# Three decay banks, one C bank, four hand-written engine orders, routing by chunk in PSUM, and unread matmuls in TensorE's waits

## The chip, the cores and the metric

One Trainium2 chip, all 8 NeuronCores. Four cores share a batch row: each computes the whole state-space part and the first expert layer for its row, then attention queries and the second expert layer for its own quarter of the tokens. The metric is device time in microseconds (us) of the slowest core. Engines: PE (TensorE), DVE (VectorE), ACT (ScalarE), POOL (GpSimd), SP (SyncE, which issues most DMAs).

## What is computed

Two sequences of 1024 tokens, width 128. In short:

```python
x = x + mamba(layernorm(x))       # 4 layers
x = x + moe(layernorm(x))         # all 1024 tokens on each core
x = x + attention(layernorm(x))   # random features, sine and cosine
x = x + moe(layernorm(x))         # own 256 tokens
# one mamba layer
h = rms(x, norm_w);  xi, z = split(h @ W_in.T)
xc = silu(conv_b + sum(xp[:, k:k+L] * conv_w[:, k] for k in range(4)))
delta, B, C = split(xc @ W_x.T);  delta = softplus(delta @ W_dt.T + b_dt)
s[t] = exp(delta[t] * A) * s[t-1] + (delta[t] * xc[t]) * B[t]   # 16 states
y = (s * C).sum(states) + D * xc;  x = x + (y * silu(z)) @ W_out.T
# one expert layer: 8 experts, top 2 of the softmax of x @ w_router,
# w1 (128x512), gelu, w2 (512x128), summed with the two weights
```

## The kernel before

**State-space part.** Channels lie on partitions (256 channels are 2 halves), tokens along the free dimension in chunks `kk` of T = 512. 4 layers of 2 chunks are 8 chunks, `kk` = 0 to 7, with 16 states `n` each, so 128 state steps. In one step ACT makes the decays `m_a_ps` of both halves (`decay`, L1237, into two PSUM banks, each free again when its scan is done), POOL makes `m_bx` = u * B (L1424, up to 5 ahead; B's rows come by broadcast DMA), DVE scans both halves into `m_h` (L1330), and the product with C goes to DVE (L1341, 10 of 16 states, C spread by PE into one of two banks `m_c_ps`, L1135) or POOL (L1435, 6 states). PE adds each product into `m_y_ps` (L1123, two matmuls by the identity). The skip term D * xc is a matmul by a diagonal (L1115) that starts each sum.

**The next chunk's preparation** is laid among the steps of this one, at steps set by `WHEN_PE`, `WHEN_ACT` and `WHEN_DVE`: root mean square (`ms` L179, `rstd` L194 and L196, twelve small POOL operations from L204, `spread` L186, `hn` L1282), four-tap convolution (L1072), `sg` and `xc` (L1185, L1187, L1288), `bc` (L1086), `parts` (L1202 to L1207), `dt` (L1094), softplus (`softplus` L1211, L1213; `log1p` L1216; POOL's `lost` L1399 to L1403; DVE `s1` L1298 and `delta` L1303, `u` L1305), `z` (L1079, L1191, L1293). The chunk before is closed by `gate` (L1311), `out` (L1102) and `residual` (L1317). Every engine runs its list in order, with semaphore waits.

**Later stages.** A norm is mean, centre, square, variance, an inverse root (`inverse_root`: seed and three Newton rounds on DVE, 11 small operations), spread and scale. An expert step (`g`, an expert on 512 tokens) is `hidden` (12 matmuls), gelu and rounding on ACT, the remainder `f_gl` on POOL (L522), `output` (12 matmuls) and a weighted addition on DVE. Routing (`ffn_vector`, L557 to L584) is some twenty small DVE operations; it ran for all 1024 tokens at once, after both chunks' router logits, before step 2's output. `split_weights` rounds an expert's weights and makes their remainder on DVE (L533, L539). In attention PE, ACT, DVE and POOL work through 8 key blocks and 4 query groups; `mask_kv` (L844) must end before a query matmul.

Of the kernel before, what the change touches and what calls it, by code (L numbers as in the profile page):

```python
# [47 lines left out]
C_BANKS = 2  # L48
# [8 lines left out]
FOLD_AT = 6  # L57
ROOT_AT = 4
LOW_AT = 11
LOST_AT = 13  # L60

POOL_N = (1, 4, 6, 8, 10, 12)
# [3 lines left out]
SUMS_WHEN = {1: (0,), 3: (2,), 4: (1,), 5: (3,), 6: (5,), 7: (4,), 8: (7,), 9: (6,), 10: (9,), 11: (8,),  # L66
             12: (11,), 13: (10,), 14: (13,), 15: (12, 14), 16: (15,)}
SUMS_FIRST = (0, 3, 4, 9, 10)


WHEN_PE = {1: (("out",),), 2: (("ms",),), 4: (("spread",),), 5: (("conv", 1, 0), ("conv", 1, 1)),
           6: (("conv", 0, 0),), 7: (("conv", 0, 1),), 9: (("bc",),), 10: (("dt",),), 14: (("z",),)}
WHEN_ACT = {2: (("sq",),), 7: (("sg", 1),), 8: (("sg", 0),), 9: (("parts",),), 11: (("softplus",),),
            12: (("log1p",),), 13: (("diag",),), 15: (("zth",),)}
WHEN_DVE = {0: ("gate",), 1: ("residual",), 2: ("rstd",), 4: ("hn",), 7: ("xc1",), 8: ("xc0",), 13: ("s1",),
            14: ("delta",), 15: ("z",)}
NEXT = ("out", "gate", "residual")


EARLY_PE = {3: "mean", 6: "var", 9: "spread"}  # L80
EARLY_ACT = {5: "square", 8: "weights0", 10: "weights1", 12: "tokens"}
EARLY_DVE = {2: "merge", 4: "center", 7: "root", 10: "scale", 12: "rest0", 14: "rest1"}

CONSTS = 5
# [106 lines left out]
def root_seed(dve, step, done, e, y, ps, scale=1.0, eps=EPS):  # L191


    dve.tensor_scalar(e, ps, scale, eps, ALU.mult, ALU.add).then_inc(step, 1)  # L194
# [4 lines left out]
def root_rounds(pool, step, done, e, t, y):

    at = done + 2
    for i in range(RSQRT_ROUNDS):
# [1663 lines left out]
```

## Time and profile before

| | |
|---|---|
| median of 2 runs | 845.17 us (840.13 to 850.2) |
| the profiled execution's own time | 847.43 us |
| its span, slowest core (7) | 845.6 us |
| spans of the eight cores | 821.8 to 845.6 us |
| PE / DVE / ACT / POOL busy | 84% / 74% / 49% / 70% |
| matmuls recorded | 1970 |

The time is the span and some 1.8 us around it. Busy shares are means over stages with different limits; the state-space part is about 570 us of the span, the first expert layer about 125, attention with its norms about 60, the second expert layer about 30. "PEclk" is the share of the full clock that TensorE was granted.

### The profile page before, as it was taken

Reading aid. Unit: us, or ns where it says so; the run is one execution under the profiler, and the core shown is the slowest. Engines: PE = TensorE matmul, PEld = TensorE weight load, DVE = VectorE, ACT = ScalarE, POOL = GpSimd, SP = SyncE. Lnnn points to the kernel's source line nnn. Section 1 sums busy time; section 2 is a strip of 40 time slices with the busy share of each in tenths; the row PEclk is TensorE's granted clock in tenths of the full one; section 3 lists DMA queues with packets and bytes.
Section 4 is the critical chain, followed back from the end, with each engine's and each line's share of the span. In section 5 each row is a group of like instructions: output and inputs, shape, how many; then the busy total and the mean of one; then the engine's idle time right before and its main releaser. Section 6 shows DMA issues by size and latency. Waiting matters only on the chain.

```text
span 845.6 us, 6828 instructions; the slowest of 8 cores (821.8 to 845.6 us)
## 1 busy us (share of the span) xinstructions
PE 714.2 (84%) x1970; PEld 368.3 (44%) x1970; DVE 629.8 (74%) x698; ACT 417.0 (49%) x670; POOL 590.4 (70%) x351
## 2 busy tenths in 40 slices
PE   4669788979978797898889789898789599989878
PEld 2224333323433342343344234333347377767867
DVE  3088598489769958875986898599965868758455
ACT  1544633363463436346334634634344377728556
POOL 1289688687978778796887879789833389831136
PEclk7968877868897987788779798778777699999669
DMA  5242353243415134332633224253010010000000
GB/s 145 64 114 99 53 116 78 83 85 48 146 55 133 55 100 75 84 106 58 116 72 97 74 58 141 54 100 99 26 50 1 26 50 26 1 26 1 1 1 7
DMA packets 31561, 57.59 MB, mean 68 GB/s; under 512 B 4876, under 2 KB 6284, under 8 KB 31524
## 3 DMA queue, kind: packets, MB, share of 16 engines
q1 hardware_dynamic: 30660, 55.90, 26.6%
q10 hardware_dynamic: 864, 1.26, 0.5%
q8 instruction: 16, 0.26, 0.1%
q14 instruction: 21, 0.17, 0.1%
HBM read 56.49 MB, written 0.66 MB: 68 GB/s over the span
## 4 chain that ended last, share of the span: by engine, by line
PE 55%; DVE 24%; issue 10%; ACT 9%; DMA 1%; POOL 1%; DVEq 0%; SPq 0%; POOLq 0%; ACTq 0%
PE m_y_ps L1123 16%; DVE m_h L1330 12%; PE banks L1072 8%; PE f_y_ps L425 3%; PE banks L1102 3%; PE f_y_ps L422 2%; DVE m_pd L1341 2%; PE f_y_ps L429 2%; ACT m_a_ps L1237 2%; PE f_h_ps L403 2%; PE f_h_ps L404 2%; PE f_h_ps L405 2%; PE m_c_ps L1135 2%; PE banks L1086 2%; PE a_kv_ps L720 2%
## 5 line engine op out<-in xcount | busy, mean ns | idle before, releaser
L1424 POOL TENSOR_TENSOR m_bx<-m_u,m_bb 128x1024 f32<-128x1024 f32 x128 | 298.4, 2356 | 23.0 <-DVE m_u L1305 23.0
L1237 ACT ACTIVATE m_a_ps<-m_delta,m_aneg 128x512 f32<-128x512 f32 x256 | 173.6, 687 | 215.7 <-DVE m_h L1330 215.5
L1123 PE MATMUL m_y_ps<-m_pd,ident 128*128 128x512 f32 x320 | 188.7, 720 | 0.0
L1330 DVE TENSOR_TENSOR_SCAN m_h<-m_a_ps,m_carry,m_bx 128x512 f32<-128x512 f32 x128 | 157.0, 1268 | 23.8 <-ACT m_a_ps L1237 23.4
L1330 DVE TENSOR_TENSOR_SCAN m_h<-m_a_ps,m_bx 128x512 f32<-128x512 f32 x128 | 149.2, 1207 | 33.9 <-ACT m_a_ps L1237 33.1
L522 POOL TENSOR_TENSOR f_gl<-f_g,f_gh 128x1024 fp32r<-128x1024 f32 (+1 forms) x48 | 102.1, 2141 | 51.7 <-ACT f_gh L502 51.2
L1435 POOL TENSOR_TENSOR m_pq<-m_h,m_cc 128x1024 f32<-128x1024 f32 x48 | 113.8, 2372 | 10.7 <-DVE m_h L1330 6.2
L1123 PE MATMUL m_y_ps<-m_pq,ident 128*128 128x512 f32 x192 | 111.5, 711 | 0.0
L1123 PEld LDWEIGHTS m_y_ps<-m_pd,ident 128*128 128x128 f32 x320 | 68.1, 225 | 86.9 <-issue 85.0
L1135 PE MATMUL m_c_ps<-m_bc,m_bc_sel 64*128 64x512 f32 x80 | 44.1, 553 | 66.9 <-DVE m_pd L1341 66.6
L1341 DVE TENSOR_TENSOR m_pd<-m_h,m_c_ps 128x1024 f32<-128x1024 f32 x80 | 97.7, 1221 | 2.8
L1072 PE MATMUL banks<-m_hn,m_weff 128*128 128x512 f32 x128 | 72.1, 706 | 11.9 <-DVE m_hn L1282 6.0
L1135 PEld LDWEIGHTS m_c_ps<-m_bc,m_bc_sel 64*128 64x128 f32 x80 | 16.3, 205 | 133.8 <-DVE m_pd L1341 102.0
L497 ACT ACTIVATE f_g<-f_h_ps,f_bias 128x512 f32<-128x512 f32 (+1 forms) x96 | 54.3, 610 | 39.1 <-PE f_h_ps L405 38.9
L1123 PEld LDWEIGHTS m_y_ps<-m_pq,ident 128*128 128x128 f32 x192 | 42.3, 228 | 55.0 <-issue 54.0
L1393 POOL TENSOR_TENSOR m_bc<-m_raw,m_hi 64x512 fp32r<-64x512 f32 x8 | 10.1, 1262 | 60.8 <-ACT m_hi L1207 60.8
L1072 PEld LDWEIGHTS banks<-m_hn,m_weff 128*128 128x128 f32 x128 | 27.0, 221 | 45.1 <-issue 37.8
L502 ACT ACTIVATE f_gh<-f_g 128x1024 fp32r<-128x1024 f32 (+1 forms) x48 | 44.0, 918 | 1.5
L1079 PE MATMUL banks<-m_hn,m_wp 128*128 128x512 f32 x32 | 29.8, 1086 | 11.2 <-DVE m_dd L1298 11.2
L403 PE MATMUL f_h_ps<-f_xh,f_wh 128*128 128x512 f32 (+1 forms) x96 | 37.3, 389 | 0.6 <-ACT f_g L497 0.3
L425 PE MATMUL f_y_ps<-f_gh,f_wl 128*128 128x512 f32 (+1 forms) x96 | 37.1, 397 | 0.0
L422 PE MATMUL f_y_ps<-f_gh,f_wh 128*128 128x512 f32 (+1 forms) x96 | 35.5, 378 | 1.1 <-DVE f_part L597 1.1
(202 smaller groups left out, 975.9 us busy)
## 6 DMA issues: line engine op xcount, KB each, us to landing
m_bb<-rows SPq DMA_DIRECT2D x128, 256.0 KB, 4.9
m_cc<-rows SPq DMA_DIRECT2D x48, 256.0 KB, 6.3
f_w<-in_ew SPq DMA_DIRECT2D x8, 512.0 KB, 3.5
m_cw<-in_cw SPq DMA_DIRECT2D x3, 512.0 KB, 7.9
m_wp<-in_wp SPq DMA_DIRECT2D x3, 386.5 KB, 4.5
a_w<-in_aw SPq DMA_DIRECT2D x1, 538.0 KB, 3.8
x<-in_x SPq DMA_DIRECT2D x2, 256.0 KB, 5.5
m_cw<-in_cw ACTq DMA_DIRECT2D x1, 512.0 KB, 9.2
```

What stands on the lines that cost most here:

```text
L403: pe.matmul(h_ps, f.wh[ex][:, rows], f.xh[:, cols], start=True, stop=False)
L425: pe.matmul(y_ps, f.wl[ex][:, rows[b]], gh[:, b, :], start=False, stop=False)
L497: act.activation(f.g[:, g % 2, b, 0:e.width], f.h_ps[b][:, 0:e.width], ACT.Gelu_apprx_tanh, bias=f.bias[:, ex * BIAS + b:ex * BIAS + b + 1 ...
L522: pool.tensor_tensor(f.gl[:, g % 2, b, 0:e.width], f.g[:, g % 2, b, 0:e.width], f.gh[:, g % 2, b, 0:e.width].bitcast(F32), ALU.subtract).t ...
L1072: mm = pe.matmul(bank[h], m.weff[:, tap, h * P:(h + 1) * P], m.hn[:, c * T + tap:c * T + tap + T], start=(tap == 0), stop=(tap == TAPS - 1))
L1123: mm = pe.matmul(y_ps[:, h, :], k.ident[:], p[:, h, :], start=False, stop=(at == STATES))
L1135: pe.matmul(c_ps[:, i % C_BANKS, :], m.bc_sel[:, STATES + n:STATES + n + 1].broadcast_to([BC_ROWS, P]), m.bc[:, kk % CHUNKS, :], start=Tru ...
L1237: act.activation(a_ps[:, h, :], m.delta[:, kk % CHUNKS, h, :], ACT.Exp, scale=m.aneg[:, h * STATES + n:h * STATES + n + 1]).then_inc(s.a, 1)
L1330: dve.tensor_tensor_scan(m.h[:, g % H_RING, h, :], a_ps[:, h, :], m.bx[:, g % BX_RING, h, :], 0.0 if first else m.carry[:, h, n:n + 1], AL ...
L1341: dve.tensor_tensor(m.pd[:, i % PD_RING], m.h[:, g % H_RING], cb, ALU.mult).then_inc(s.pd, 1)
L1424: pool.tensor_tensor(m.bx[:, g % BX_RING], m.u[:, kk % CHUNKS], bb, ALU.mult).then_inc(s.bx, 1)
L1435: pool.tensor_tensor(m.pq[:, i % PP_RING], m.h[:, g % H_RING], cb, ALU.mult).then_inc(s.pp, 1)
```

## The change

It moves, adds and removes the following.

- `C_BANKS` 2 to 1, new `A_BANKS` = 3: half-step i's decay now waits for scan i-3 instead of i-2. The spread of C for a product waits for the product before it. DVE takes 11 of 16 products, POOL 5.
- The four `WHEN_*` tables give way to `PE_ORDER`, `ACT_ORDER`, `DVE_ORDER`, `POOL_ORDER`.
- `u` goes from DVE to POOL (not for chunk 0); two POOL passes of `lost` go to ACT (`up`, `kept`); `s1` (now `floor`) writes PSUM.
- The diagonal matmuls go; ACT writes D * xc straight into `m_y_ps` after the gate (`skip`), and PE's sums are added to it.
- Inverse roots: one input operation on DVE, then one `pow` on POOL.
- Opening: each chunk's centring and variance alone, fold and `lost` on DVE, fewer DMAs waited for, three unread matmuls.
- First expert layer: four experts' first-chunk steps lead; routing runs per chunk, its working tiles in PSUM, chunk 0's started inside the last state-space chunk.
- Unread matmuls (`busy`) in attention, the last norm and the second expert layer; `mask_kv` after the last reduction.

```diff
-C_BANKS = 2
+C_BANKS = 1
+A_BANKS = 3
-POOL_N = (1, 4, 6, 8, 10, 12)
+POOL_N = (1, 5, 7, 9, 12)
...
+def root_power(pool, step, r, k, e, y, n):
-    at = done + 2
-    for i in range(RSQRT_ROUNDS):
...
+    pool.wait_ge(step, ROOT_STEPS * r + 1)
+    pool.tensor_tensor(y, e, k.minus_half[:, 0:n], ALU.pow).then_inc(step, 1)
...
+            self.order[0:2 * AHEAD] = [(ex, t) for t in range(2) for ex in range(AHEAD)]
...
+def busy(pe, f, ps, times):
+    for _ in range(times):
+        pe.matmul(ps, f.wh[0][:, 0:P], f.wh[0][:, 0:T], start=True, stop=True)
...
+            self.ex = ex
+        self.p, self.p2, self.eq0, self.eq1, self.chosen, self.wt, self.wr1 = (
+            work_tile(work, i, self.blocks) for i in range(1, 8))
...
-MASK_AT = TB + 1
+MASK_AT = TB + GROUPS - 1
...
+        if u >= PER_CHUNK:
+            busy(pe, f, a.ps[0][:], 2 if u < TB else 1)
+    busy(pe, f, a.ps[0][:], 5)
     pe.wait_ge(s.od, 1)
...
         if at == 1:
-            wait(pe, s.gate, kk)
-            pe.wait_ge(s.diag, kk // CHUNKS + 1)
-            pe.wait_ge(s.xc, HALVES * (kk + 1))
-            for h in range(HALVES):
-                mm = pe.matmul(y_ps[:, h, :], m.dg[:, h, :], m.xc[:, kk % CHUNKS, h, :], start=True, stop=False)
-            mm.then_inc(s.dsum, 1)
+            pe.wait_ge(s.skip, kk + 1)
...
+            act.activation(m.up[:], m.ey[:], ACT.Copy, bias=1.0).then_inc(s.up, 1)
+        elif piece == "kept":
...
+            act.activation(m.dd[:], m.up[:], ACT.Copy, bias=1.0, scale=-1.0).then_inc(s.kept, 1)
...
+        i = HALVES * g + h
+        wait(act, s.h, i - A_BANKS + 1)
+        act.activation(a_ps[:, i % A_BANKS, :], m.delta[:, kk % CHUNKS, h, :], ACT.Exp,
+                       scale=m.aneg[:, h * STATES + n:h * STATES + n + 1]).then_inc(s.a, 1)
...
+            mm = act.activation(y_ps[:, h, :], m.xc[:, c, h, :], ACT.Copy, scale=m.dc[:, kk // CHUNKS % 2, h:h + 1])
+        mm.then_inc(s.skip, 1)
...
+            if kk:
+                pool.wait_ge(s.delta, kk + 1)
+                pool.tensor_tensor(m.u[:, c], m.delta[:, c], m.xc[:, c], ALU.mult).then_inc(s.u, 1)
...
+            weights_rest(dve, e1, f, 0)
+            weights_rest(dve, e1, f, 1)
+            last_gate()
+            routes[0].first()
+            last_residual()
             merge(1)
+            routes[0].second()
...
```

PE's order in the middle of a chunk, from the next chunk's convolution (L1072) to its `dt` (L1094), before. `m_pd` and `m_pq` rows are sums, `m_c_ps` rows spreads of C:

```order
L1072 MATMUL banks<-m_hn,m_weff 128x512 x4
L1123 MATMUL m_y_ps<-m_pd,ident 128x512 x2
L1135 MATMUL m_c_ps<-m_bc,m_bc_sel 128x512
L1072 MATMUL banks<-m_hn,m_weff 128x512 x2
L1123 MATMUL m_y_ps<-m_pd,ident 128x512 x2
L1072 MATMUL banks<-m_hn,m_weff 128x512 x2
L1123 MATMUL m_y_ps<-m_pq,ident 128x512 x2
L1135 MATMUL m_c_ps<-m_bc,m_bc_sel 128x512
L1123 MATMUL m_y_ps<-m_pd,ident 128x512 x2
L1123 MATMUL m_y_ps<-m_pq,ident 128x512 x2
L1086 MATMUL banks<-m_xc,m_wp 128x512 x2
L1135 MATMUL m_c_ps<-m_bc,m_bc_sel 128x512
```

The same place now (L1141 is the convolution, L1155 `bc`, L1163 `dt`, L1207 a spread of C, L1194 a sum):

```order
L1141 MATMUL banks<-m_hn,m_weff 128x512 x6
L1194 MATMUL m_y_ps<-m_pd,ident 128x512 x2
L1207 MATMUL m_c_ps<-m_bc,m_bc_sel 128x512
L1141 MATMUL banks<-m_hn,m_weff 128x512 x2
L1194 MATMUL m_y_ps<-m_pq,ident 128x512 x2
L1155 MATMUL banks<-m_xc,m_wp 128x512 x2
L1207 MATMUL m_c_ps<-m_bc,m_bc_sel 128x512
L1163 MATMUL banks<-m_dtr,m_wdt 128x512 x2
L1194 MATMUL m_y_ps<-m_pd,ident 128x512 x2
L1207 MATMUL m_c_ps<-m_bc,m_bc_sel 128x512
L1194 MATMUL m_y_ps<-m_pq,ident 128x512 x2
```

One sum stands between the last tap pair and `bc` instead of three, and `dt` follows one spread after it.

ACT's order from the second `sg` to the next decays after `log1p`, before (L1202 to L1207 are `parts`, L1211 and L1213 softplus, L1216 its logarithm with a table load on each side):

```order
L1185 ACTIVATE m_sg<-banks,m_hcb 128x512 [waits m_xc_ps,m_delta,m_hcb]
L1187 ACTIVATE m_sg<-m_sg 128x512 [waits m_sg]
L1237 ACTIVATE m_a_ps<-m_delta,m_aneg 128x512 [waits m_h] x2
L1202 ACTIVATE m_dtr<-banks 64x512 [waits m_bcp_ps]
L1206 ACTIVATE m_raw<-banks 64x512 [waits m_bc,m_rows]
L1207 ACTIVATE m_hi<-banks 32x512
L1237 ACTIVATE m_a_ps<-m_delta,m_aneg 128x512 [waits m_h] x4
L1211 ACTIVATE m_sg<-banks 128x1024 [waits m_d_ps]
L1213 ACTIVATE m_ey<-m_sg 128x1024 [waits m_ab]
L1237 ACTIVATE m_a_ps<-m_delta,m_aneg 128x512 [waits m_h] x2
```

And now:

```order
L1256 ACTIVATE m_sg<-banks,m_hcb 128x512 [waits m_xc_ps,m_delta,m_hcb]
L1258 ACTIVATE m_sg<-m_sg 128x512 [waits m_sg]
L1309 ACTIVATE m_a_ps<-m_delta,m_aneg 128x512 [waits m_h] x2
L1265 ACTIVATE m_dtr<-banks 64x512 [waits m_bcp_ps]
L1269 ACTIVATE m_raw<-banks 64x512 [waits m_bc,m_rows]
L1270 ACTIVATE m_hi<-banks 32x512
L1309 ACTIVATE m_a_ps<-m_delta,m_aneg 128x512 [waits m_h] x2
L1274 ACTIVATE m_sg<-banks 128x1024 [waits m_d_ps]
L1276 ACTIVATE m_ey<-m_sg 128x1024 [waits m_ab]
L1278 ACTIVATE m_sg<-m_ey 128x1024 [waits m_ey]
```

`parts` stands behind state 10's decays instead of state 9's (before, `sg` stood behind 8's, now behind 9's), and softplus follows one step after it instead of two.

## Rows read from the trace of the kernel before

**Rows 1.** Cores: span, mean granted clock of TensorE.
```profile
core 2: 821.8 us, clock 0.879
core 7: 845.6 us, clock 0.815
```

**Rows 2.** Busy us by stretch: length, PE, PEld, DVE, ACT, POOL, PEclk, DMA.
```profile
337.00:410.00 73.00, 63.55 (x125) 26.20 (x123) 56.48 (x53) 34.93 (x61) 58.47 (x38) 0.77 0.32 80
...
632.00:673.00 41.00, 30.67 (x116) 22.68 (x115) 28.53 (x49) 17.05 (x22) 18.84 (x9) 0.70 0.04 13
673.00:757.00 84.00, 80.67 (x336) 59.88 (x335) 60.76 (x65) 56.33 (x74) 62.22 (x24) 0.99 0.08 26
...
806.00:818.00 12.00, 7.99 (x35) 7.47 (x35) 6.72 (x31) 6.74 (x13) 2.02 (x3) 0.50 0.00 0
```

**Rows 3.** Tile `m_u`: its writes, durations in ns min/median/max, first and last start.
```profile
L1305 DVE TENSOR_TENSOR m_u<-m_delta,m_xc x8: 1224/1224/1225, 44.7 to 554.8; 128x1024 f32<-128x1024 f32 x8
```

**Rows 4.** Waits of DVE from 46 to 556: us in total, times, longest.
```profile
DVE m_h L1330 <- ACT m_a_ps L1237: 56.5, 14, 5.8
DVE m_xc L1288 <- ACT m_sg L1187: 21.8, 7, 5.5
DVE m_hn L1282 <- issue: 12.0, 7, 3.0
```

**Rows 5.** Timeline of DVE in one chunk: start, us, what, idle before.
```profile
388.81 4.71 DVE L1330 TENSOR_TENSOR_SCAN m_h<-m_a_ps,m_bx 128x512 f32<-128x512 f32 x4 [5.84 <-ACT m_a_ps L1237]
```

**Rows 6.** Timeline of ACT in the same chunk.
```profile
386.29 0.59 ACT L1202 ACTIVATE m_dtr<-banks 64x512 f32<-64x512 f32 x1 [6.35 <-PE banks L1086]
...
392.03 1.02 ACT L1211 ACTIVATE m_sg<-banks 128x1024 f32<-128x1024 f32 x1
```

**Rows 7.** The chain that ended last: start, us, what.
```profile
591.09 2.28 DVE ln_t L220
...
608.16 0.48 PE m_c_ps L1135
...
630.13 2.12 PE banks L1102 x4
...
644.49 1.07 PE banks L186 x8
```

**Rows 8.** Timeline of POOL in one chunk.
```profile
355.21 0.20 POOL L204 TENSOR_TENSOR m_t<-m_y 128x4 f32<-128x4 f32 x1 [4.71 <-DVE m_y L196]
...
358.30 0.20 POOL L210 TENSOR_TENSOR m_y<-m_y,m_t 128x4 f32<-128x4 f32 x1
...
398.71 2.34 POOL L1403 TENSOR_TENSOR m_dd<-m_dd,m_ey 128x1024 f32<-128x1024 f32 x1
```

**Rows 9.** Timeline of DVE in the opening.
```profile
17.99 0.75 DVE L1282 SCALAR_TENSOR_TENSOR m_hn<-xn,m_wp,banks 128x512 f32<-128x512 f32 x1
...
50.72 2.34 DVE L1330 TENSOR_TENSOR_SCAN m_h<-m_a_ps,m_bx 128x512 f32<-128x512 f32 x2 [0.22 <-POOL m_bx L1424]
```

**Rows 10.** Timeline of DVE behind the last chunk: last product, end of routing.
```profile
623.32 1.22 DVE L1341 TENSOR_TENSOR m_pd<-m_h,m_c_ps 128x1024 f32<-128x1024 f32 x1
...
654.36 0.22 DVE L578 TENSOR_TENSOR f_wt<-f_both,f_p 128x64 f32<-128x64 f32 x1
654.62 2.26 DVE L581 CAST f_w<-f_wt 128x64 bf16<-128x64 f32 x1
```

**Rows 11.** Busy us of PE by stretch, then granted clock.
```profile
228.00:232.00 4.00, 4.00 (x9) 0.81 0.76 242
232.00:236.00 4.00, 4.00 (x10) 0.97 0.06 22
```

**Rows 12.** The chain again: an expert matmul at 0.81, and at full clock.
```profile
629.87 0.26 PE f_h_ps L405
...
675.89 0.23 PE f_h_ps L403
```

**Rows 13.** Timeline of DVE in attention: the mask.
```profile
792.71 0.46 DVE L844 TENSOR_TENSOR a_kvm<-a_kv_ps,a_w 128x288 f32<-128x288 f32 x1 [4.85 <-PE a_kv_ps L720]
```

More of the change, by code:

```diff
@@ L56 @@
 LOADS_AT = 6
[L57 to L60, printed above, removed]
-POOL_N = (1, 4, 6, 8, 10, 12)
-DVE_N = tuple(n for n in range(STATES) if n not in POOL_N)
[L66 to L84, printed above, removed]
+POOL_N = (1, 5, 7, 9, 12)
+DVE_N = tuple(n for n in range(STATES) if n not in POOL_N)
+PE_ORDER = (
[3 rows of a table added]
+ACT_ORDER = (
[5 rows of a table added]
+DVE_ORDER = (
[5 rows of a table added]
+POOL_ORDER = (
+    ("u", "p"), ("u", "p"), ("u", "p"), ("u", "p"), ("u", "p"), ("u", "p"), ("u", "p", ("root",), ("fold",)),
+    ("u", "p"), ("u", "p"), ("u", "p"), ("u", "p"), ("u", "p"), ("u", "p"), ("u", "p"), ("u", "p"),
+    (("low",), ("lost",), "u", "p"))
+EARLY_PE = {3: "mean", 6: "var", 9: "spread", 12: "logits"}
+EARLY_POOL = {7: "power"}
+EARLY_ACT = {5: "square", 8: "weights0", 10: "weights1", 12: "tokens", 14: "exp"}
+EARLY_DVE = {2: "merge", 4: "center", 7: "root", 10: "scale", 13: "shift"}
+CONSTS = 4
 EXPERTS = 8
+AHEAD = 4
 HIDDEN = 512
@@ L614 @@
+def ffn_vector(dve, e, s, k, f, x):
+    route = Routing(dve, e, s, k, f, 0, f.ps[0], f.ps[0], work_tile(f.ps[0], 0, step_blocks(e, 0)))
+    route.shift()
+    route.first()
+    route.second()
+    route.parts()
+    route.turned()
+    for g in range(e.last):
+        drain(dve, e, s, f, x, g)
 TB = SEQ // P
@@ L990 @@
 STEPS = (LAST + 1) * STATES
-SUMS = [g for i in range(STEPS + 1) for g in sums_at(i)]
+SUMS = [g for kk in range(LAST + 2) for items in PE_ORDER for m in items if isinstance(m, int)
+        for g in (state_of(kk, m),) if g is not None and (m < 0 or kk <= LAST)]
 SUM_AT = {g: i + 1 for i, g in enumerate(SUMS)}
@@ L1104, in out_proj, with prime @@
         mm.then_inc(s.out_ps, 1)
+    def prime():
+        scaled()
+        for h in range(HALVES):
+            mm = pe.matmul(y_ps[:, h, :], k.ident[:], m.xc[:, 0, h, :], start=True, stop=True)
+        mm.then_inc(s.primed, 1)
     def accumulate(g):
@@ L1341, in product @@
             dve.tensor_tensor(m.pd[:, i % PD_RING], m.h[:, g % H_RING], cb, ALU.mult).then_inc(s.pd, 1)
[L1343 to L1347 removed]
+    for items in DVE_ORDER:
+        for item in items:
+            if isinstance(item, tuple) and item[0] not in ("gate", "residual"):
+                project(0, *item)
+            if item == ("hn",):
+                first_rms(dve, s, l, m, ln, 1)
+                first_roots(dve, l, ln)
+            if item == ("xc", 0):
+                rest_of_norm()
     for kk in range(LAST + 1):
@@ L1644, in _, with rouse @@
         def _(pe):
+            def rouse(times):
+                for _ in range(times):
+                    pe.matmul(bank[0], m.sg[:, 0, 0:P], m.sg[:, 0, :], start=True, stop=True)
+            pe.wait_ge(io.warm, 1)
+            rouse(2)
             pe.wait_ge(io.norm, 16)
```

664 lines of the change are left out of this document (376 added, 288 removed), and 13 rows, old and new, of tables (ACT_ORDER, DVE_ORDER, PE_ORDER).

## Prediction, made before the changed kernel had run

> **What bounds the kernel now.** I read the cores first. The profiled core 7 is the slowest; core 2, whose TensorE was granted 0.879 of its clock instead of 0.815, ends 24 us sooner [rows 1]. So PE's speed counts somewhere. Next, where the time lies: `u` is written once per chunk, first at 44.7 and last at 554.8, seven intervals of (554.8 - 44.7) / 7 = 72.9 us [rows 3]. In such a stretch no engine is full: PE 63.55, POOL 58.47, DVE 56.48, ACT 34.93 of 73 [rows 2]. The time is a chain of waits between them. DVE, which scans, shows them: over the seven intervals it waits 56.5 for decays, 21.8 for `xc`'s sigmoid, 12.0 for `hn`'s spread [rows 4], 90.3 in all or 12.9 per chunk. The longest, 5.84 [rows 5], has its cause on ACT: `m_dtr` there waits 6.35 for PE's `bc`, and state 9's and 10's decays stand behind it in ACT's list [rows 6]. PE in turn reaches `bc` only after three sums. So the bound is the round PE, ACT, DVE of the next chunk's projections, with decays made too little ahead to bridge it; PE itself is near.
>
> **The change: engine sums of a chunk.** PE: a pair of fp32 matmuls takes 2.12 at the clock of 0.81, a spread of C 0.48, the small spreads 1.07 [rows 7]. Before: 16 sums, one diagonal, eight projection pairs, 25 x 2.12 + 10 x 0.48 + 2 x 1.07 = 59.9. Now 24 x 2.12 + 11 x 0.48 + 2.1 = 58.3. DVE: its share is 72.9 - 12.9 = 60.0 at most (smaller waits are in it); one product more and `u` less cancel, both being 128x1024 operations of 1.22 [rows 3, 10]. 60.0 stays. POOL: 58.47 [rows 2], `u` in for a product out, of like length; two of three `lost` passes go, about 2; the root's twelve operations, 3.3 from 355.21 to 358.50, behind a wait of 4.71 [rows 8], shrink to one, asked for two steps later. About 53 with `pow`. ACT: 34.93 plus `up` and `kept` (1.02 each [rows 6]) and the skip's two halves (together about one such) gives 38. Nothing falls below 60.0, so 12.9 is the most that a chunk gains. At least it gains the 5.84, because `bc` now follows one sum after the last tap pair: 67.1 at worst unless C's single bank costs something.
>
> **Between them, by a walk through the four orders,** with the durations above, 2.36 for a state's two scans (4.71 for four [rows 5]), 1.2 for a 128x1024 DVE operation. DVE starts state 0 at 0. PE still has sums 12 and 14, then spreads C: product 0 from 2.4 to 3.6. Sum 15 ends at 4.5, gate 4.6 to 5.8, `out` to 8.0, residual 8.2 to 8.9 (wait 0.1). Product 2 ends 12.5; PE, idle for 1.3, spreads C by 13.1, then sums 2 and 1 and C to 17.8, long before product 4 at 18.6. The root's input is there at 15, `spread` needs it only at 17.8: that slack of 2.8 hides `pow`, and `hn` (19.8) no longer waits. Convolution 21.5 to 27.9, sum 4, C at 30.5 for product 8 at 31.1. Fourth tap pair to 32.6, sigmoid to 34.1, `xc` at 34.2 where DVE is ready at 33.0: 1.2 waited. `bc` ends 37.1, `parts` 39.0. Meanwhile DVE scans states 9 and 10 (to 39.6) on decays that ACT made before `parts`, and the third bank already holds half of what follows: the 5.84 is gone. Softplus and `up` hold ACT from 40.8 to 43.9; state 12's scan waits 0.4. `kept` and `lost` end near 49.4, `floor` runs at once, `delta` ends 53.1, and `u` on POOL (2.35, as its other products) and the first `m_bx` end by 58.5. `z` on PE ends 56.5. DVE ends product 15 at 61.5, and PE is as far behind as at the start. So 61.5, of which PE rests some 3. Semaphore hops are not in it; I put 2 on top: **63.5**, near the 60.0 end, as no wait above 1.3 was met. Seven intervals: 7 x 9.4 = **66 us less** (7 x 5.84 = 41 to 90).
>
> **Last chunk.** From `u` at 554.8 to product 15's end at 624.5 [rows 3, 10] are 69.7. Its added work falls: two remainders of expert weights go behind it, Newton's rounds go. But POOL now stops at slot 7 for DVE's root, so the next `m_bx` is late once: 2.4 and, with the product behind it, 1.2 more. I take **6 less** (0 to 9).
>
> **Opening.** `hn` starts at 17.99, the first scan at 50.72 [rows 9]. Now the root no longer waits for all constants, nor for 22 Newton operations on DVE; `hn` should start near 13.5. Two POOL passes leave the softplus, the norm's scaling leaves the path, while `z`'s matmuls wait longer. **6 less** (2 to 9). `pow` runs there for the first time; what it costs to set up, no row shows.
>
> **Behind the last product.** 623.32 + 1.22 = 624.5 is the start, 673 the point from which the expert steps follow one another; in 632 to 673 PE is busy 30.67 of 41 [rows 2]. On the path lie the routing operations and the last four of them near 2.26 each, against 0.22 for the one before them [rows 10]: they stand beside POOL's `f_gl`. With PSUM tiles and half the tokens before PE needs them, I expect to lose those 8; the weights' remainders (2.4) and `second` on DVE come in, and casts of weights now meet POOL. **8 less** (14 less to 3 more). The rest of the layer, 84 us with PE at 80.67 [rows 2], stays.
>
> **Later stages.** Two norms lose Newton's 2.28 each [rows 7]. In attention the mask waits 4.85 for kv sums [rows 13]; behind it the last sines now run before it, and query matmuls are to run at full clock. The last norm, at 0.50 now with PE busy 7.99 of 12 [rows 2], has its matmuls halved. The added matmuls (about 25, each a step of 0.23 [rows 12]) fall into waits, except perhaps 1 us; if the cover is gone they cost 6. **11 less** (3 to 15). Sum: 6 + 66 + 6 + 8 + 11 = 97; 847.4 - 97 = 750. The profiled execution lies 2 above the median shown, inside its spread, so I leave **750**.
>
> **Rivals.** *C's one bank eats half the gain.* A spread must now fit between two products with only two scans between (2.36), while PE holds runs of 6.4 (three tap pairs). Against it: the walk meets no such wait over 1. If the seven intervals stay at 67.1, 750 + 25 = 775. Chance 0.2.
>
> *TensorE's clock in the first expert layer.* Core 7's clock was 0.81 and went to 0.97 at 232 with PE busy throughout [rows 11], and after the lull before 673 it was 0.99 for 84 us [rows 2]. A denser kernel may carry 0.81 into the layer: matmuls follow at 0.26 instead of 0.23 [rows 12], 24 a step, 16 steps, 0.03 x 24 x 16 = 12 more: 762. Chance 0.12, since the 0.81 let go while work lasted. The Trainium skill ("TensorE: Matmul & The Clock Gate", on the HAM clock gate) says that a die with three cores on dense matmuls falls to 13/16 and holds it while the load lasts; by that rule the layer would run at 0.81 and the time be 762. Rows 11 disagree with it.
>
> *Slower.* The same single bank, but chained: each spread stands behind a whole sum that PE could only begin when DVE let it, so every one of 11 products waits up to 2.12 more, a chunk takes 61.5 + 23 = 84.8, and the time is 847.4 - 31 + 7 x 11.9 = 900. It decides from 1.3 per product on, where 14 per chunk eat the other 31. For it: PE's floor of 58.3 leaves little slack. Against: in the walk PE spreads C ahead of nearly every product. Chance 0.03.
>
> *The gain is not there:* `pow` or its setup costs tens of us and takes it back; 840. Chance 0.03; the nearest row is 0.20 for a POOL operation of this size [rows 8], the far bound the 3.3 that it replaces.
>
> **Numbers.** Forecast 0.62 (735 to 768), bank 0.2, clock 0.12, slower 0.03, no gain 0.03. The range 730 to 785 takes in the first three. Over 2% (about what a measurement of this kernel tells from no change) faster: 0.94; within: 0.03; slower: 0.03.
>
> **What would show it.** `m_u` intervals near 63.5, with DVE's waits for decays under 2 per chunk; PE busy over 58 of them; no PE gap of 3 us within a chunk. `hn` near 13.5 and the first scan near 44. Routing casts near 0.2. Full clock in the query matmuls. I am wrong if DVE or PE wait long for C (`m_c_ps`, `m_pd`), if POOL's `pow` takes over 2.8, or if 0.81 stands in the first expert layer.

## The result and the profile after

The changed kernel takes 732.3 us (median of 11 runs, 727.35 to 736.8). The kernel before took 843.22 beside it (10 runs). The ratio is 0.867, with a 95% interval of 0.863 to 0.871: 111 us less, where 97 were forecast. The time lies inside the range, near its fast end, and under the 735 to 768 that the prediction gave to its forecast proper. The profiled execution took 727.37 us, 120 less than the one before.

The page of the changed kernel, its busy line and its granted clock in 40 slices, and two rows of its cores, the fastest and the slowest [as rows 1]:

```profile
PE 636.8 (88%) x1990; PEld 333.3 (46%) x1990; DVE 605.2 (83%) x662; ACT 435.6 (60%) x698; POOL 569.2 (78%) x274
...
PEclk7878998999999899999899999986999999989999
```

```profile
core 2: 717.0 us, clock 0.945
...
core 6: 725.6 us, clock 0.936
```

DVE went from 74% to 83% of the span, and no core is held at 0.82. Two intervals of the state-space part by stretch (PE, PEld, DVE, ACT, POOL, clock), then the first expert layer and attention [as rows 2]:

```profile
98.00:157.00 59.00, 53.44 (x123) 21.94 (x122) 57.78 (x52) 35.87 (x54) 58.31 (x27) 0.94 0.37 113
157.00:217.00 60.00, 54.35 (x129) 22.48 (x128) 59.01 (x55) 39.20 (x69) 56.75 (x26) 0.97 0.38 96
525.00:640.00 115.00, 111.05 (x456) 81.09 (x454) 82.42 (x117) 76.77 (x101) 85.38 (x34) 0.97 0.10 31
647.00:688.00 41.00, 40.55 (x252) 32.24 (x251) 29.93 (x58) 29.79 (x55) 6.74 (x12) 0.97 0.00 1
```

DVE is now full in a chunk (57.8 of 59, 59.0 of 60), and POOL nearly. `u` on POOL, chunks 2 to 8 [as rows 3], then DVE's waits from 40 to 520 [as rows 4]:

```profile
L1539 POOL TENSOR_TENSOR m_u<-m_delta,m_xc x7: 2347/2362/2372, 97.5 to 454.8; 128x1024 f32<-128x1024 f32 x7
```

```profile
DVE m_pd L1441 <- issue: 5.2, 3, 1.9
DVE m_h L1430 <- POOL m_bx L1544: 4.3, 2, 3.4
DVE xn L1414 <- PE banks L1171: 3.7, 3, 1.6
DVE m_z L1384 <- ACT m_zth L1262: 3.7, 1, 3.7
```

Six intervals of (454.8 - 97.5) / 6 = 59.55 us. The 56.5 us of waiting for decays, the 21.8 for the sigmoid and the 12.0 for `hn` [rows 4] are gone. PE was busy for 53.4 and 54.4 us of these two intervals, not for over 58. The time between the same points of both traces (core 7 before, core 6 after):

| from, to | before | after | change | forecast |
|---|---|---|---|---|
| start, first `u` | 44.7 | 42.05 | -2.65 | -6 |
| first to eighth `u` | 510.1 | 412.75 | -97.35 | -66 |
| eighth `u`, last product on DVE | 68.5 | 69.6 | +1.1 | -6 |
| last product, input of norm 2's root | 131.5 | 117.3 | -14.3 | -8 |
| from there to the end | 90.7 | 83.9 | -6.8 | -11 |
| sum | | | -120.0 | -97 |

The "last product" is its start. The chunks gained 31 us more than forecast, the rest 8 less. The rows for the small stages (DVE's timeline, then POOL's):

```profile
16.95 0.75 DVE L1374 SCALAR_TENSOR_TENSOR m_hn<-xn,m_wp,banks 128x512 f32<-128x512 f32 x1 [4.16 <-PE banks L192]
...
46.93 1.22 DVE L1384 SCALAR_TENSOR_TENSOR m_z<-m_zth,banks 128x1024 f32<-128x1024 f32 x1 [3.66 <-ACT m_zth L1262]
48.11 2.34 DVE L1430 TENSOR_TENSOR_SCAN m_h<-m_a_ps,m_bx 128x512 f32<-128x512 f32 x2
...
537.92 0.19 DVE L634 CAST f_w<-f_y_ps 128x32 bf16<-128x32 f32 x1
...
641.70 0.17 DVE L199 TENSOR_SCALAR ln_e<-ln_ps 128x8 f32<-128x8 f32 x1 [1.81 <-PE ln_ps L185]
645.75 0.69 DVE L272 TENSOR_TENSOR xn<-xn,ln_ps 128x512 f32<-128x512 f32 x1 [3.89 <-PE ln_ps L192]
```

```profile
11.77 1.91 POOL L205 TENSOR_TENSOR m_y_first<-m_e_first,minus_half 128x4 f32<-128x4 f32 x1 [10.94 <-DVE m_e_first L199]
...
492.38 1.02 POOL L205 TENSOR_TENSOR ln_y<-ln_e,minus_half 128x4 f32<-128x4 f32 x1 [13.66 <-DVE ln_e L199]
```

### The profile page after: what moved, and what is told of

Same layout as the page of the kernel before. It is cut to its first block and busy times, and to the rows that moved or that the text cites. A ratio compares the mean times of both kernels' runs of the same rounds, so it can differ in the third digit from the quotient of the medians.

```text
span 725.6 us, 6790 instructions; the slowest of 8 cores (717.0 to 725.6 us)
## 1 busy us (share of the span) xinstructions
PE 636.8 (88%) x1990; PEld 333.3 (46%) x1990; DVE 605.2 (83%) x662; ACT 435.6 (60%) x698; POOL 569.2 (78%) x274
## 5 line engine op out<-in xcount | busy, mean ns | idle before, releaser
L1194 PE MATMUL m_y_ps<-m_pd,ident 128*128 128x512 f32 x352 | 176.4, 633 | 0.0
L1441 DVE TENSOR_TENSOR m_pd<-m_h,m_c_ps 128x1024 f32<-128x1024 f32 x88 | 107.3, 1219 | 8.9 <-issue 5.2
L1194 PEld LDWEIGHTS m_y_ps<-m_pd,ident 128*128 128x128 f32 x352 | 67.5, 200 | 79.9 <-issue 77.5
L1555 POOL TENSOR_TENSOR m_pq<-m_h,m_cc 128x1024 f32<-128x1024 f32 x40 | 94.3, 2358 | 11.6 <-DVE m_h L1430 11.2
L1194 PE MATMUL m_y_ps<-m_pq,ident 128*128 128x512 f32 x160 | 82.5, 641 | 7.5 <-POOL m_pq L1555 7.5
L1207 PE MATMUL m_c_ps<-m_bc,m_bc_sel 64*128 64x512 f32 x88 | 45.1, 513 | 38.9 <-DVE m_pd L1441 38.9
L1207 PEld LDWEIGHTS m_c_ps<-m_bc,m_bc_sel 64*128 64x128 f32 x88 | 16.6, 189 | 103.9 <-DVE m_pd L1441 69.9
L1141 PE MATMUL banks<-m_hn,m_weff 128*128 128x512 f32 x128 | 60.9, 621 | 0.8 <-DVE m_hn L1374 0.8
L1194 PEld LDWEIGHTS m_y_ps<-m_pq,ident 128*128 128x128 f32 x160 | 31.7, 207 | 47.2 <-issue 39.2
L655 DVE SCALAR_TENSOR_TENSOR f_part<-f_y_ps,f_bias,f_wb 128x512 f32<-128x512 f32 (+1 forms) x24 | 15.9, 662 | 29.2 <-PE f_y_ps L438 19.3
L1141 PEld LDWEIGHTS banks<-m_hn,m_weff 128*128 128x128 f32 x128 | 23.8, 195 | 29.3 <-issue 27.7
L408 PE MATMUL f_h_ps<-f_xh,f_wh 128*128 128x512 f32 (+1 forms) x96 | 35.2, 367 | 0.5 <-ACT f_g L517 0.4
L205 POOL TENSOR_TENSOR ln_y<-ln_e,minus_half 128x8 f32<-128x8 f32 (+2 forms) x5 | 6.7, 1343 | 35.3 <-DVE ln_e L199 35.3
```

The costliest lines, as they stand in the source:

```text
L1141: mm = pe.matmul(bank[h], m.weff[:, tap, h * P:(h + 1) * P], m.hn[:, c * T + tap:c * T + tap + T], start=(tap == 0), stop=(tap == TAPS - 1))
L1194: mm = pe.matmul(y_ps[:, h, :], k.ident[:], p[:, h, :], start=False, stop=(at == STATES), skip_group_check=True)
L1207: pe.matmul(c_ps[:, i % C_BANKS, :], m.bc_sel[:, STATES + n:STATES + n + 1].broadcast_to([BC_ROWS, P]), m.bc[:, kk % CHUNKS, :], start=Tru ...
L1441: dve.tensor_tensor(m.pd[:, i % PD_RING], m.h[:, g % H_RING], cb, ALU.mult).then_inc(s.pd, 1)
L1555: pool.tensor_tensor(m.pq[:, i % PP_RING], m.h[:, g % H_RING], cb, ALU.mult).then_inc(s.pp, 1)
```

## Experiments

Where nothing else is said, a time stands against the changed kernel's: 732.3 us, and 730.65 in a second comparison (below). Intervals are from `u` to `u` on the profiled kernel's slowest core, where no other is named. Of the variants of the changed kernel, only the early logarithm and the second run of the last version ran on the chip of the 730.65; the others ran on two other chips, so that a difference of a microsecond or two is not certain for them.

### Two decay banks, two C banks

```diff
-C_BANKS = 1
-A_BANKS = 3
+C_BANKS = 2
+A_BANKS = 2
```

> The changed kernel with the old division of PSUM: two banks for C and two for the decays; the new order stays. In the changed kernel u follows u in chunks 2 to 7 at 59.55 us, with VectorE busy for 56.7 to 59.0 of it. Theory A, the third decay bank carries a good part of the gain: with two banks ScalarE can write a state's first decay only after the scan of the state before, and one of its long pieces (1.0 us each, four in a row around softplus) then reaches VectorE; DVE waits for decays come back, some 3 to 8 us a chunk (27 waits in a chunk by about 0.2), the interval becomes 62 to 67 us and the kernel 20 to 60 us slower than the changed one (750 to 790 us). Theory B, the order and the work taken off VectorE do it alone: interval under 60.5 us, the kernel within 8 us of the changed one (732 to 740 us).

743.96 us median; the two of its four runs with all cores over 0.92 took 740.1 and 740.7, 9 more than the changed kernel. Tile `m_u`, and DVE's waits from 98 to 455:

```profile
L1539 POOL TENSOR_TENSOR m_u<-m_delta,m_xc x7: 2353/2362/2373, 98.0 to 466.6; 128x1024 f32<-128x1024 f32 x7
```

```profile
DVE m_pd L1441 <- PE m_y_ps L1194: 6.1, 5, 1.4
...
DVE m_h L1430 <- ACT m_a_ps L1309: 2.1, 3, 0.7
```

The interval is 61.4, below A's 62 and above B's 60.5. Decays are waited for 2.1 us in six intervals where A wanted 3 to 8 in each; most of the loss stands before products. So with two decay banks the chunk keeps about four fifths of what it gained over a core of the kernel before without the low clock (69.0 us, below).

### The banks alone, in the kernel before

```diff
-C_BANKS = 2
+C_BANKS = 1
+A_BANKS = 3
...
-            wait(act, s.h, HALVES * (g - 1) + h + 1)
-            act.activation(a_ps[:, h, :], m.delta[:, kk % CHUNKS, h, :], ACT.Exp,
+            i = HALVES * g + h
+            wait(act, s.h, i - A_BANKS + 1)
+            act.activation(a_ps[:, i % A_BANKS, :], m.delta[:, kk % CHUNKS, h, :], ACT.Exp,
```

> The kernel before with one C bank and three decay banks, and nothing else of the change: the old order, u on VectorE, the skip by matmuls. Theory A, decay banks matter: VectorE's waits for decays (the interval of 72.9 us held some 10 us of them) go by half or more, the interval becomes 66 to 69 us and the kernel 25 to 45 us faster than before (800 to 820 us). Theory B, what ScalarE's order puts between two decays is too long for one more bank, or the one C bank takes the gain back: C then waits for the product before and for TensorE's pieces that stand in between, and the product waits for C: interval 71 to 76 us, no more than 10 us faster than before, or slower.

837.33 us against 845.36 for the kernel before beside it, ratio 0.992 (0.986 to 0.998): theory B. DVE's waits on its slowest core (3) from 46 to 546, then `u` there and on core 0, at clocks of 0.842 and 0.883:

```profile
DVE m_h L1332 <- ACT m_a_ps L1239: 49.9, 14, 5.8
DVE m_hn L1284 <- issue: 14.6, 7, 3.0
DVE m_xc L1290 <- ACT m_sg L1188: 13.9, 7, 3.2
```

```profile
L1307 DVE TENSOR_TENSOR m_u<-m_delta,m_xc x8: 1224/1224/1226, 45.0 to 545.8; 128x1024 f32<-128x1024 f32 x8
...
L1307 DVE TENSOR_TENSOR m_u<-m_delta,m_xc x8: 1224/1224/1226, 44.5 to 527.0; 128x1024 f32<-128x1024 f32 x8
```

Intervals of 71.5 and 68.9 us. The longest wait for decays is still 5.8, as in [rows 5]. One bank more is half a state; it can't bridge a wait that comes from ACT standing behind PE. Nor do the 8 us between the two medians belong to the bank. On cores without the low clock the kernel before has the same interval, 69.0 (below). Its runs with every core above 0.87 took 826.8 to 830.1 us on two other chips, and this kernel's three with every core at 0.88 or more took 828.6 to 829.7. It only ran with fewer cores at the low clock than the kernel before beside it. So the banks alone are worth nothing that these runs show, and some 9 us in the new order.

### ACT's logarithm one state earlier

```diff
-    ("a0", "a1", ("parts",), "carry"), ("a0", "a1", "carry", ("softplus",)), ("a0", "a1", "carry"),
-    ("a0", ("kept",), "a1", "carry"), (("log1p",), "a0", "a1", "carry"), ("a0", "a1", "carry", ("zth",)))
+    ("a0", "a1", ("parts",), "carry"), ("a0", "a1", "carry", ("softplus",)), ("a0", ("kept",), "a1", "carry"),
+    (("log1p",), "a0", "a1", "carry"), ("a0", "a1", "carry"), ("a0", "a1", "carry", ("zth",)))
```

> The changed kernel with one piece of ScalarE's order moved: the logarithm with its two table loads (3.6 us) one state earlier, before the decays of state 13 instead of 14, and the operation ahead of it in state 12 instead of 13. In the changed kernel VectorE has floor and delta (2.4 us) in state 13, so it does not come to state 14's scans before the decays are there. Theory A, this fit of the orders is what took the waits for decays away (35 us in five chunks before, none in the changed kernel): state 13's decays are now late by 1 to 3 us, the interval grows to 60.5 to 62.5 us, the kernel is 7 to 20 us slower than the changed one. Theory B, three decay banks and rings give enough slack for either place: interval under 60 us, within 3 us of the changed kernel.

748.99 us, 18 more than the changed kernel's 730.65 on the same chip. `u`, and DVE's waits from 98 to 455:

```profile
L1539 POOL TENSOR_TENSOR m_u<-m_delta,m_xc x7: 2342/2346/2347, 100.4 to 476.9; 128x1024 f32<-128x1024 f32 x7
```

```profile
DVE m_h L1430 <- ACT m_a_ps L1309: 13.4, 8, 3.4
```

The interval is 62.75, 0.25 beyond A's bound, and waits for decays of up to 3.4 are back with three banks in place. Theory A: the order fits ACT's long pieces to the states in which DVE has work of its own.

### `u` back on VectorE

```diff
-            if kk == 0:
-                dve.wait_ge(s.delta, 1)
+            if True:
+                dve.wait_ge(s.delta, kk + 1)
                 dve.tensor_tensor(m.u[:, c], m.delta[:, c], m.xc[:, c], ALU.mult).then_inc(s.u, 1)
...
-            if kk:
+            if False:
                 pool.wait_ge(s.delta, kk + 1)
```

> The changed kernel with u back on VectorE in every chunk (1.22 us more for VectorE, 2.36 us less for GpSimd). Theory A, VectorE bounds the chunks now (56.7 to 59.0 us busy in 59.5): the interval grows by 1.0 to 1.3 us to about 60.7, and the kernel is 6 to 10 us slower than the changed one. Theory B, GpSimd (55.6 to 58.3 us busy) or the way from delta over u to the first b*x bounds it: the interval stays or falls, no more than 2 us slower, or faster.

742.77 us, 10 to 12 more. The profiled execution had cores 6 and 7 at 0.91, so tile `m_u` is shown on core 2, at clock 0.942:

```profile
L1402 DVE TENSOR_TENSOR m_u<-m_delta,m_xc x8: 1224/2019/2176, 39.3 to 460.8; 128x1024 f32<-128x1024 f32 x8
```

(460.8 - 39.3) / 7 = 60.2; the changed kernel over the same seven, 59.0. Theory A: DVE is the bound, though the whole time went up to 2 us past its 6 to 10. But `u` took 2.02 us, not 1.22. All its operands lie in SBUF, and POOL is at work beside it, where in the kernel before POOL stood waiting for it.

### Routing tiles in SBUF

```diff
-WORK = T // 2
+WORK = 0
...
-    route = Routing(dve, e, s, k, f, 0, f.ps[0], f.ps[0], work_tile(f.ps[0], 0, step_blocks(e, 0)))
+    route = Routing(dve, e, s, k, f, 0, f.ps[0], f.work[0], work_tile(f.work[0], 0, step_blocks(e, 0)))
...
+        f.work = [sb(f"f_work{i}", [P, 8 * 4 * EXPERTS]) for i in range(2)]
```

> The changed kernel with the routing's work tiles in SBUF instead of PSUM; everything else stays. Theory A, VectorE's operations with all operands in SBUF are held up while GpSimd works: the casts and subtractions of the parts take 1 to 2.3 us again instead of 0.19, some of the other routing operations too, the gate of the last chunk or the first drain comes 3 to 6 us later, and the kernel is 2 to 8 us slower than the changed one. Theory B, TensorE is so far behind in the first expert layer that the routing hides: the operations get longer but the kernel is within 2 us.

737.44 us, 5 to 7 more: A. From the last product to norm 2's root input it takes 649.51 - 523.96 = 125.6 where the changed kernel took 117.3. The tile's operations, and who waited for it:

```profile
L609 DVE TENSOR_TENSOR f_work<-f_work,f_c x4: 191/192/2104, 529.5 to 565.6; 128x32 f32<-128x32 f32 x4
L610 DVE TENSOR_TENSOR f_work<-f_work,rank x4: 192/193/2261, 529.7 to 567.7; 128x32 f32<-128x32 f32 x4
...
L625 DVE SCALAR_TENSOR_TENSOR f_work<-f_sel,f_work x2: 2360/2372/2384, 533.6 to 562.9; 128x32 f32<-128x32 f32 x2
...
L634 DVE CAST f_w<-f_work x2: 181/181/181, 538.9 to 570.9; 128x32 bf16<-128x32 f32 x2
...
  PE banks L447: 8.6, 2
```

In this layer not the casts but other operations are caught; one takes up to 2.38 us where it takes 0.19 alone, about the length of one POOL operation. The Trainium skill ("SBUF — State Buffer", "SBUF: two separate sides") says that a DVE operation with two SBUF inputs and a GpSimd operation that reads SBUF exclude one another for a whole instruction; these rows agree, with 2.38 us as the longest. Casts, which have one input, are long too: here in the second expert layer, with POOL at work beside them, and at 2.26 in the kernel before [rows 10]. The one in the second layer:

```profile
708.13 1.16 DVE L634 CAST f_w<-f_work 128x16 bf16<-128x16 f32 x1
```

It took 0.17 in the changed kernel. PE waits 8.6 for the first layer's weights, and the layer ends 8.3 later.

### No unread matmuls

```diff
-    for _ in range(times):
+    for _ in range(0):
         pe.matmul(ps, f.wh[0][:, 0:P], f.wh[0][:, 0:T], start=True, stop=True)
```

> The changed kernel without the unread matmuls in attention, norm 3 and the second expert layer. Theory A, they hold the granted clock up and that is worth what the prediction put into the later stages: queries go back to half the clock (0.22 us matmuls to about 0.44), attention, norm 3 and the last layer lose 3 to 8 us together, the kernel is 3 to 8 us slower than the changed one. Theory B, ScalarE bounds attention anyway and the saving of these stages came from elsewhere: less than 2 us.

737.05 us in the median; the two of its four runs with no core under 0.91 took 733.4 and 734.3, 1 to 4 more than the changed kernel's medians. The stages concerned show it better: from norm 2's root input to the end the slowest core takes 88.2 us, where the changed kernel takes 83.9. That is 4.3, theory A. The query matmuls without and with them, on core 6 of each:

```profile
L800 PE MATMUL a_o_ps<-a_kvm,a_cs x16: 279/407/408, 678.6 to 684.2; 128*128 128x36 f32 x16
```

```profile
L800 PE MATMUL a_o_ps<-a_kvm,a_cs x16: 279/279/279, 680.1 to 684.0; 128*128 128x36 f32 x16
```

From 690 to 700, around the last norm, the granted clock is 0.50 without them (core 7) and 1.00 with them (core 6). It is the same work at 1.2 instead of 2.4 GHz: a query matmul takes 0.41 us instead of 0.28, not the 0.44 and 0.22 of the expectation.

### More TensorE work, in both kernels

```diff
             p = m.pd[:, dve_count(g) % PD_RING]
+        pe.matmul(y_ps[:, 0, 0:T // 2], k.ident[:], p[:, 0, 0:T // 2], start=False, stop=False,
+                  skip_group_check=True)
```

> The changed kernel with one more matmul of 256 columns for each of the 128 state products (part of a product is so added twice, the output is not the reference's). It adds 0.43 us x 16 = 6.8 us of TensorE work a chunk at full clock, to 52 to 54 us busy of 59.5. Theory A, the fall of the granted clock to 0.81 hangs on how unbroken TensorE's stream is: TensorE is then busy for 60 of 60 us, the 0.81 of the kernel before comes back on most cores for long stretches, and with it 61 x 2.12 / 1.72 = 70 us or more a chunk: 60 to 90 us slower than the changed kernel. Theory B, it hangs on something that the change took out: the clock stays at 0.97 to 1.00, the interval becomes 61 to 64 us by TensorE as the new bound, and the kernel is 10 to 35 us slower than the changed one.

749.99 us, 18 to 19 more. A chunk on core 0, busy by stretch, and `u` on the slowest core:

```profile
98.00:160.00 62.00, 58.52 (x159) 27.89 (x160) 59.23 (x54) 36.69 (x55) 59.42 (x28) 1.00 0.36 111
```

```profile
L1541 POOL TENSOR_TENSOR m_u<-m_delta,m_xc x7: 2352/2358/2369, 97.6 to 473.5; 128x1024 f32<-128x1024 f32 x7
```

An interval of 62.65, and the clock at its highest of all runs (0.940 to 0.965 over the cores). Theory B. The Trainium skill ("TensorE: Matmul & The Clock Gate", Part 1) says that a die with three cores on dense matmuls falls to 13/16 and holds it while the load lasts; the trace doesn't agree: all eight cores ran this stream, and the chunk shown, PE busy for 58.5 of 62 us, was granted 1.00, the next 0.97.

> The kernel before with the same extra matmul of 256 columns per state product as in chunk_fill (the output is not the reference's). In the kernel before and in before_banks some cores spend most of the chunks at a granted clock of 0.81, in the changed kernel and in chunk_fill, whose TensorE is busy for 59 of 62 us, none does. Theory A, the low clock needs the gaps and bursts of the old order (TensorE falls to 1.2 GHz once or twice a chunk and comes back): the extra matmuls shorten the gaps, 0.81 gets rarer, and u follows u at 69 to 72 us on all cores: 820 to 850 us. Theory B, the low clock comes with something else of the old kernel and stays: on the cores that have it TensorE then needs about 60.7 + 8.4 = 69 us at 0.81 of a chunk and the old waits on top: interval 75 to 82 us, 860 to 920 us.

848.26 us against 828.87, ratio 1.023 (1.021 to 1.025). Its seven intervals are (553.0 - 46.4) / 7 = 72.4, at clocks of 0.909 to 0.919. The time lies in theory A's range and the interval 0.4 beyond it, but this does not decide for A: the kernel before ran with all its cores near 0.88 in 8 of 11 runs on this chip anyway, so that there was little 0.81 for the gaps to explain. Two of its five runs had cores 0 to 3 at 0.775 to 0.795 and took 914.5 and 916.5 us. What brings the low clock stays open.

### Both kernels once more, side by side

> The changed kernel itself, on the same chip as the three runs beside it. Of the two, theory A (what the cores' granted clock does to the kernel before is a good part of the 111 us): where the kernel before runs with all its cores near 0.88 (827 to 829 us), the changed one gains only 95 to 100 us (729 to 733 us), the 97 of the forecast; where it runs with some pairs of cores near 0.82, the changed kernel stays at 729 to 735 us and gains 105 to 115 us. Theory B (the clock has little to do with it): the gain is 110 us or more on either.

> The kernel before itself, for its trace. Theory A: the interval from u to u hangs on the core's clock, 69 us on cores at 0.88 and 71 to 73 us on cores at 0.82, in this profile as in the first one; the pairs of cores at the low clock need not be the same ones (they were 0, 1 and 4 to 7 there, and 2 and 3 in the profile of before_banks). Theory B: they are the same cores, each time at the same clock.

The changed kernel took 730.65 us (five of six runs within 729.4 to 731.2), the kernel before 840.91. In one run of the kernel before all cores had 0.875 to 0.882: 830.1 us. Against that the changed kernel gains 99.5, against the median 110: theory A. Tile `m_u` of the kernel before, its first profile's core 2, then the new profile's cores 0 (clock 0.834) and 2 (0.881):

```profile
L1305 DVE TENSOR_TENSOR m_u<-m_delta,m_xc x8: 1224/1225/1226, 44.3 to 527.6; 128x1024 f32<-128x1024 f32 x8
```

```profile
L1305 DVE TENSOR_TENSOR m_u<-m_delta,m_xc x8: 1224/1225/1225, 44.7 to 549.7; 128x1024 f32<-128x1024 f32 x8
...
L1305 DVE TENSOR_TENSOR m_u<-m_delta,m_xc x8: 1224/1224/1227, 44.0 to 527.1; 128x1024 f32<-128x1024 f32 x8
```

Intervals of 69.0, 72.1 and 69.0 us. The low pairs were cores 0, 1 and 4 to 7 in the first profile, 0 and 1 here, 2 and 3 in the one with the banks alone. So the low clock costs the kernel before 2.5 to 4 us a chunk, and it isn't tied to a core.

### A version that beats both

```diff
-EARLY_POOL = {7: "power"}
+EARLY_POOL = {10: "power"}
...
-            if isinstance(item, tuple) and item[0] != "skip":
+            if isinstance(item, tuple) and item[0] not in ("skip", "zth"):
...
                     decay(g, 1)
+                    if g == 0:
+                        piece(0, ("zth",))
...
-            if isinstance(item, tuple) and item[0] not in ("gate", "residual"):
+            if isinstance(item, tuple) and item[0] not in ("gate", "residual", "z"):
...
                     product(g)
+                    if g == 0:
+                        project(0, "z")
```

> The changed kernel with two pieces moved: GpSimd's power for the early norm from behind state 7 of the last chunk to behind state 10, so that it does not stand 13.7 us waiting for VectorE with b*x queued behind it (VectorE then waited 4.3 us for b*x); and the first chunk's z, with ScalarE's tanh ahead of it, from before the first scan to behind the first product (VectorE waited 3.7 us for it, while b*x was there 2.3 us before the scan). Theory A: last chunk 3 to 4 us shorter, first scan 2.3 us earlier of which 1.2 is given back, together 3.5 to 5.5 us faster than the changed kernel. Theory B: the scale of the early norm, behind state 10 on VectorE, now waits for power and spread and gives the first part back: 0 to 2 us.

> The kernel of late_power_z once more, beside the changed kernel on the same chip. Its trace showed the first scan at 42.2 us from its start after u at 38.5 (3.7 us between them, 6.1 in the changed kernel) and one wait of 2.5 us for b*x left in the last chunk. Theory A: 3.5 to 5.5 us faster than after_again. Theory B: its 725.5 us were the other chip's, and it is within 2 us of after_again.

725.53 us on one chip and 726.42 on the other, there 4.2 less than the changed kernel's 730.65, with every run of it (720.9 to 727.4) under every run of the other (from 729.4). DVE in the opening, in the first of the two runs:

```profile
42.17 2.34 DVE L1432 TENSOR_TENSOR_SCAN m_h<-m_a_ps,m_bx 128x512 f32<-128x512 f32 x2 [2.46 <-POOL m_bx L1548]
44.54 1.22 DVE L1443 TENSOR_TENSOR m_pd<-m_h,m_c_ps 128x1024 f32<-128x1024 f32 x1
45.68 1.21 DVE L1386 SCALAR_TENSOR_TENSOR m_z<-m_zth,banks 128x1024 f32<-128x1024 f32 x1
```

On the slowest cores of the second comparison (2 here, 3 in the changed kernel) the first scan starts at 44.6 instead of 48.6; from it to the eighth `u` are 410.3 instead of 407.7; from there to the last product 521.3 - 454.9 = 66.4 instead of 528.2 - 456.3 = 71.9, and DVE's 4.3 us of waiting for `m_bx` there are gone; the rest takes 203.2 instead of 201.2. Of the 3.9 us at the first scan, 2.4 come from the move (3.7 us from `u` to the scan instead of 6.1), the others from an opening that was faster on this core. So 6.9 us are won up to the last product and 2.0 given back behind it. Theory A in the total, though the last chunk gained more than it said (5.5) and the chunks gave back more (2.6). The ratio to the kernel before is 0.8665 (0.861 to 0.872), the changed kernel's beside it 0.872 (0.866 to 0.878).

## Why the prediction came out as it did

**What bounds the kernel** held: a round of waits of DVE for PE and ACT. When it was cut, DVE became full, at 59.55 us a chunk. The floor of 60.0 was put right, though a bit high: it still held small waits.

**The chunk term was mis-sized, 66 for 97.** The step that failed is the walk's first line, PE pairs at 2.12 us, the price at 0.81, carried into the changed kernel. At full clock a pair takes 1.72, in the chain of the changed kernel and already in that of the kernel before:

```profile
530.69 1.72 PE banks L1171 x4
```

```profile
71.66 1.72 PE m_y_ps L1123 x4
```

The waits that the walk met (1.2 for `xc`, 0.4 for state 12) are absent, and the mean of the seven intervals is 412.75 / 7 = 59.0, not 63.5. That the price made this difference is supported by the run with the extra matmul: PE was busy for 58.5 us of a chunk there, what the walk had it at, and the intervals were 61.4 to 62.65 over the cores, beside the walk's 61.5 and its 2 for hops.

Over the same seven intervals a core of the kernel before without the low clock takes 527.6 - 44.3 = 483.3. So orders, moved work and banks together gained 70.5; the other 26.8 come from the low clock, which that profile had on its slowest core and this one has nowhere. That 70.5 is near the 66 is chance: the forecast was 72.9 to 63.5, the finding is 69.0 to 59.0. Within the 70.5, three parts were taken back alone in the new kernel: the third bank 1.9 a chunk, the logarithm's place 3.2, `u` on POOL 1.2. Which of the other moves brought the rest was not separated.

**The banks** got too much weight beside the order. The prediction gave the vanished 5.84 to `bc` coming earlier and the third bank together; the bank alone took nothing off that wait, and nothing off a chunk at like clock.

**Opening, 6 forecast, 2.65 measured** between the two slowest cores. By the medians of the eight cores the first `u` came at 40.3 instead of 44.9, 4.6 sooner. On the slowest core `hn` came at 16.95 and the first scan at 48.1, not at 13.5 and near 44; on core 2 `hn` came at 12.62. What differs is TensorE's clock, 0.51 from 8 to 20 us on core 6 and 1.00 on core 2. The spread behind the root, on core 2 and on core 6:

```profile
11.53 1.05 PE L192 MATMUL banks<-ident,m_y_first 128*128 128x128 f32 x8
```

```profile
15.00 1.91 PE L192 MATMUL banks<-ident,m_y_first 128*128 128x128 f32 x8
```

The first `pow` takes 1.91 on core 6 and 1.02 on core 2. It is no setup: it is long where DVE's fold of the convolution weights began just before it (core 6: 11.57, the `pow` 11.77), and short where the fold came later (core 2):

```profile
11.57 1.23 DVE L1493 TENSOR_TENSOR m_weff<-m_cw,m_wp 128x1024 f32<-128x1024 f32 x1
```

```profile
9.29 1.02 POOL L205 TENSOR_TENSOR m_y_first<-m_e_first,minus_half 128x4 f32<-128x4 f32 x1 [8.47 <-DVE m_e_first L199]
```

And `z` with its tanh, which the prediction saw waiting longer but did not price, held DVE for 3.7 ahead of the first scan.

**Last chunk, 6 less forecast, 1.1 more measured.** POOL's stop at state 7 was named, with 3.6 us; it stood 13.7, and DVE lost 4.3. The gain beside it (Newton's rounds and the remainders gone) is not to be seen in the sum; that was the mis-sized part. On cores without the low clock this piece was 70.6 before, and 69.3 to 72.1 after. Moving the stop gave back 5.5.

**Behind the last product, 8 forecast, 14.3 measured,** just outside its bound of 14. The mechanism was right. PSUM tiles alone are worth 8.3; casts took 0.19. The other 6 were not separated.

**Later stages, 11 forecast, 6.8 measured.** In norm 2 nothing was gained (input of the root to own tokens 6.47 before, 6.48 after). Newton's 2.28 went, but `pow` takes 1.64 for 128x8, so that the spread starts only 0.3 sooner after the root's input, and it takes 3.78 instead of 3.48, as the granted clock over this stretch is 0.60 where it was 0.74. The 0.20 that the nearest row gave for a POOL operation of this size was far off: 1.02 for 128x4. The unread matmuls were worth 4.3.

**The rivals.** C's single bank: PE waited 22.1 us for products before spreads (98 to 455), which the prediction had named as a sign of being wrong, but DVE lost at most 3.6 there to late spreads; with two C banks the kernel isn't faster, though that run also takes a decay bank away. The clock of 0.81 in the first expert layer did not come: 0.97 over 115 us. The slower case and the costly `pow` did not come either.

## What to carry to other kernels

Where a chain of waits bounds a loop, look first at what stands in front of the late operation in its engine's list; a buffer more bridged nothing here until the order let the producer go ahead (then 9 us), and one long piece moved by one state cost 18 us. Price the changed kernel's operations at a clock that it may have, not only at the one that the profiled core had: compare two cores of one profile, and if they differ, carry both prices through the sum. An engine near full makes its own wait in a neighbour's list dear, so a request that waits for it belongs as late as its reader allows.

## What the runs showed of the hardware

- The lowered clock (0.81 in stretches, down to 0.76 in the mean of a core) came to pairs of cores, 0 and 1, 2 and 3, 4 and 5, 6 and 7, and to other pairs from run to run. The densest stream of matmuls did not bring it in four runs. A core of the kernel before has 0.88 without it; of 35 runs in three comparisons, 26 had a core under 0.86 (13 of 13, 3 of 11 and 10 of 11 on the three chips). A core of the changed kernel has about 0.93; of 18 runs two had a core at 0.91 or less (one at 0.91, 736.8 us, and one with cores 0 to 3 near 0.80, 789.9 us, 59 more than the others), and of 38 runs of its variants seven had a core that far under its usual clock. Why the changed kernel is freer of it was not found.
- A DVE operation whose operands all lie in SBUF took up to one POOL operation longer when POOL was at work: 1.22 became 2.02 in the median for `u`, 0.19 became 2.37 for a 128x32 one. It goes the other way too: the opening's `pow` took 1.86 to 1.91 instead of 1.02 on the three of eight cores where a DVE operation of 1.23 us with SBUF operands had begun 0.2 us before it.
- POOL's `pow` takes 0.71 us for 128x2, 1.02 for 128x4 and 1.64 to 1.71 for 128x8.
